# First coefficient rows loaded apart, and a reordered tail, in a token MLP, attention and routed FFN kernel

### What is the reference?

```python
feats = abs(byte_ids / 127.5 - 1)                  # [16, 1024], the same in all 64 columns, since cos^2 + sin^2 = 1
h = feats @ W1 + b1                                # W1 [64, 128]
h = layernorm(h) * ln_g + ln_b
h = gelu(h) @ W2 + b2                              # [16, 1024, 64]
n = layernorm(h)
h = h + softmax(n @ n.T / sqrt(64)) @ n            # per batch of 1024 tokens
f = relu(layernorm(h) @ Wi.T + bi)                 # [.., 128]; 64 groups of 256 tokens, each with one of 16 experts
for l in range(2):
    f = relu(f @ Ws[l].T + bs[l] + f @ Wr[l, e].T + br[l, e] + f)
out = h + f @ Wo.T + bo
```

### Which lines change?

It does six things. The bias row's product waits for its own load and goes to a bank of its own, and VectorE folds the two rows one after the other. `load_rows` takes a range of steps: the first step's rows are loaded ahead of the others' with a semaphore of their own, and TensorE waits for the others only in step 1, where the projection of batch 0 now stands ahead of that wait; two runs of filler products are shorter. GpSimd's `widen(0)` in the last turn waits until the second-layer inputs of batch 13 are split. In the tail, ScalarE's square for batch 15 stands ahead of the relus of batch 13 and its root between them, and VectorE's `ctx_out(B1)` ahead of `result(B - 4, ...)`. TensorE's `outer_end(1)` stands ahead of the transposes of batch 14. Two of the last four stores are issued by ScalarE.

```diff
@@ -48,10 +48,10 @@
 ROWS = 2 * PARTS * PARTS
 EPS = 1e-5
 TINY = 1e-30
-PREP_FOLD = 5
+PREP_FOLD = 7
 GW_STEPS = 1 + 4 + 2 + 2
-PREP_VAR = 18
-PREP_PARTS = 25
+PREP_VAR = 20
+PREP_PARTS = 27
 ENTRY = 4 * H + 2
 WI_SCALE = 64.0
 Y_SCALE = 1024.0
@@ -194,7 +194,7 @@
         staging = stage[:, :].rearrange("p (e r) -> p e r", r=EROW)
         scratch = nc.dram_tensor("mlp_rows", [ROWS, B * T], F16, kind="Internal").ap()
 
-        s_load = {k: sem(f"s_load_{k}") for k in ("w1", "rows", "x", "w2", "ln_b", "route", "ffn", "table")}
+        s_load = {k: sem(f"s_load_{k}") for k in ("w1", "b1", "rows", "first", "x", "w2", "ln_b", "route", "ffn", "table")}
         s_ident = sem("s_ident")
         s_ones = sem("s_ones")
         s_warm = sem("s_warm")
@@ -298,14 +298,15 @@
             eng.dma_start(scratch.rearrange("(c n) (p f) -> c p n f", c=PARTS, f=P)[copy],
                           mr_part[:, :, :, :].rearrange("p n k f -> p (n k) f")).then_inc(s_scratch, 16)
 
-        def load_rows(eng, quads):
-
-
-            eng.wait_ge(s_scratch, 32)
-            eng.wait_ge(s_zero, 1)
+        def load_rows(eng, quads, steps, there):
+
+
             for quad in quads:
                 tokens = scratch.rearrange("r (u k t) -> k r u t", k=QUADS, t=HALF)
-                eng.dma_start(mlp_x[quad * P // QUADS:(quad + 1) * P // QUADS:P // QUADS // ROWS, :, :], tokens[quad]).then_inc(s_rows, 16)
+                eng.dma_start(mlp_x[quad * P // QUADS:(quad + 1) * P // QUADS:P // QUADS // ROWS, steps, :],
+                              tokens[quad][:, steps, :]).then_inc(there, 16)
+
+        FIRST, LATER = slice(0, 1), slice(1, B // 2)
 
         def by_place(part):
 
@@ -341,6 +342,11 @@
 
             return by_half(ap)[:, :, 2 * n:2 * n + 2, :]
 
+        def store_side(eng, n, f):
+
+            eng.dma_start(out[B1, (4 * f + 2 * n) * P:(4 * f + 2 * n + 2) * P, :].rearrange("(k p) d -> p k d", p=P),
+                          by_half(y_out[:, Q1, :])[:, f, 2 * n:2 * n + 2, :]).then_inc(end["store"], 16)
+
         def by_parity(ap):
 
             return ap[:, :].rearrange("p (j f t) -> p f j t", f=2, t=P)
@@ -356,14 +362,17 @@
         @block.sync
         def _(sp):
             sp.dma_start(w1_sb[:, :], w1).then_inc(s_load["w1"], 16)
-            sp.dma_start(b1_sb[:, :], b1).then_inc(s_load["w1"], 16)
+            sp.dma_start(b1_sb[:, :], b1).then_inc(s_load["b1"], 16)
             sp.dma_start(mask_sb[:, :, :], row_mask).then_inc(s_load["rows"], 16)
             sp.dma_start(w2_sb[:, :], w2).then_inc(s_load["w2"], 16)
             sp.dma_start(b2_sb[:, :], b2x2).then_inc(s_load["w2"], 16)
 
             sp.wait_ge(s_prep, PREP_PARTS)
             store_rows(sp, 0)
-            load_rows(sp, (0, 1))
+            sp.wait_ge(s_scratch, 32)
+            sp.wait_ge(s_zero, 1)
+            load_rows(sp, (0, 1), FIRST, s_load["first"])
+            load_rows(sp, (0, 1), LATER, s_rows)
 
             def turned(b, q):
 
@@ -447,9 +456,7 @@
             store(B2, Q2)
             for n in range(2):
                 sp.wait_ge(end["out"], n + 1)
-                for f in range(2):
-                    sp.dma_start(out[B1, (4 * f + 2 * n) * P:(4 * f + 2 * n + 2) * P, :].rearrange("(k p) d -> p k d", p=P),
-                                 by_half(y_out[:, Q1, :])[:, f, 2 * n:2 * n + 2, :]).then_inc(end["store"], 16)
+                store_side(sp, n, 0)
             sp.wait_ge(end["store"], 64)
             for q in range(2):
                 sp.wait_ge(s_store[q], 16 * (B // 2 - q))
@@ -551,6 +558,8 @@
                     rstd(1, n2, i - 1)
                     low_y(i - 1)
                 if last:
+
+                    wait(pool, s_h2_lo, NG * B2)
                     widen(0)
                 if has(2):
                     rstd(0, n1, i + 2)
@@ -573,10 +582,11 @@
                               start=True, stop=True)
 
 
-            pe.wait_ge(s_load["w1"], 32)
+            pe.wait_ge(s_load["w1"], 16)
             pe.wait_ge(s_ones, 1)
             pe.matmul(ps_a[:, 0:H], ones[:, :], w1_sb[:, :], start=True, stop=True).then_inc(s_usum, 1)
-            pe.matmul(ps_a[:, H:2 * H], ones[0:1, :], b1_sb[:, :], start=True, stop=True).then_inc(s_usum, 1)
+            pe.wait_ge(s_load["b1"], 16)
+            pe.matmul(ps_b[:, 0:H], ones[0:1, :], b1_sb[:, :], start=True, stop=True).then_inc(s_usum, 1)
 
             pe.wait_ge(s_ident, 4)
             keep_awake(36, ps_c[:, :])
@@ -587,9 +597,9 @@
                     m = pe.matmul(ps_b[:, 0:H], mask16[:, t, :], gw_part[:, n, v, :],
                                   start=(t == 0), stop=(t == 2 * PARTS - 1))
             m.then_inc(s_gw_rows, 1)
-            keep_awake(14, ps_c[:, :])
+            keep_awake(11, ps_c[:, :])
             pe.wait_ge(s_gw_rows, 2)
-            pe.wait_ge(s_rows, 16 * QUADS)
+            pe.wait_ge(s_load["first"], 16 * QUADS)
             pe.wait_ge(s_load["w2"], 32)
 
             def scores(i, q, g):
@@ -607,9 +617,21 @@
                                           queries[f][:, f * HALF:(f + 1) * HALF], start=(n == 0), stop=(n == 2))
                     m.then_inc(s_score, 1)
 
+            def project(u, e):
+                b = 2 * (u - 1) + e
+                wait(pe, s_gelu, b + 1)
+                wait(pe, s_ht[e], u - 1)
+                for f in range(2):
+                    m = pe.matmul(hid[e][f * D:(f + 1) * D, :], w2_sb[:, :],
+                                  probs[:, b % 4, f * HALF:(f + 1) * HALF], start=True, stop=True)
+                m.then_inc(s_w2, 1)
+
             def mlp_step(u):
 
 
+                if u == 1:
+                    project(1, 0)
+                    pe.wait_ge(s_rows, 16 * QUADS)
                 if u < STEPS:
                     wait(pe, s_gelu, 2 * u)
                     for e in range(2):
@@ -619,7 +641,7 @@
                                           start=True, stop=True)
                         m.then_inc(s_hid, 1)
                 if u == 0:
-                    keep_awake(10, ps_c[:, :])
+                    keep_awake(5, ps_c[:, :])
                 if u >= 2:
                     for e in range(2):
                         b = 2 * (u - 2) + e
@@ -634,13 +656,8 @@
                     scores(0, 0, 0)
                 if 1 <= u <= STEPS:
                     for e in range(2):
-                        b = 2 * (u - 1) + e
-                        wait(pe, s_gelu, b + 1)
-                        wait(pe, s_ht[e], u - 1)
-                        for f in range(2):
-                            m = pe.matmul(hid[e][f * D:(f + 1) * D, :], w2_sb[:, :],
-                                          probs[:, b % 4, f * HALF:(f + 1) * HALF], start=True, stop=True)
-                        m.then_inc(s_w2, 1)
+                        if u > 1 or e == 1:
+                            project(u, e)
 
             for u in range(STEPS + 1):
                 mlp_step(u)
@@ -845,8 +862,8 @@
                 m.then_inc(end["wo"], 1)
 
             outer_end(0)
+            outer_end(1)
             y_transposes(B2, bank[0])
-            outer_end(1)
             for n in range(2):
                 pe.wait_ge(end["y"], n + 1)
                 for j in (2 * n, 2 * n + 1):
@@ -872,9 +889,12 @@
             act.activation(warm[:, 0:1], eps_sb[:, 0:1], ACT.Gelu).then_inc(s_warm, 1)
             act.wait_ge(s_prep, PREP_PARTS)
             store_rows(act, 1)
-            load_rows(act, (2, 3))
+            act.wait_ge(s_scratch, 32)
+            act.wait_ge(s_zero, 1)
+            load_rows(act, (2, 3), FIRST, s_load["first"])
             act.wait_ge(s_gw_rows, 1)
             act.activation(mlp_w[:, :], ps_b[:, 0:H], ACT.Identity).then_inc(s_gw_rows, 1)
+            load_rows(act, (2, 3), LATER, s_rows)
             act.wait_ge(s_load["ln_b"], 16)
             act.wait_ge(s_load["w2"], 32)
 
@@ -995,14 +1015,15 @@
             inner_relus(B2)
 
             wait(act, s_wo, B3)
+            square(n2, ysq, B1)
             for g in range(NG):
                 if g == 2:
-                    square(n2, ysq, B1)
+                    act.wait_ge(n2["ssq"], B)
+                    act.wait_ge(n2["norm"], B1)
+                    act.activation(lnstat[:, 1, 1, :], lnstat[:, 1, 0, :], ACT.Sqrt, bias=eps_sb[:, 0:1])\
+                       .then_inc(end["std"], 1)
                 act.wait_ge(s_l2, 2 * B3 + g // 2 + 1)
                 relu(h3[:, group(g)], group_bank(bank[0:2], g), wsel[:, Q3, g, 4 * H + 1:4 * H + 2].bitcast(F32), s_h3)
-            act.wait_ge(n2["ssq"], B)
-            act.wait_ge(n2["norm"], B1)
-            act.activation(lnstat[:, 1, 1, :], lnstat[:, 1, 0, :], ACT.Sqrt, bias=eps_sb[:, 0:1]).then_inc(end["std"], 1)
             act.wait_ge(s_wide_sum, 1)
             act.wait_ge(s_h2_lo, NG * B2)
             for g in range(NG):
@@ -1031,6 +1052,9 @@
                 act.wait_ge(end["wo"], n + 1)
```

(15 more changed lines are left out.)

### What did one profiled run look like?

One profiled execution on the slowest core, in us unless ns is written; L12 is line 12 of the kernel. 1 busy time (PEld: TensorE's weight loads), 2 busy tenths in 40 slices (PEclk: granted clock), 3 DMA queues, 4 the chain that ended last, 5 costly groups with the idle time before them and its releaser, 6 DMA issues.

```text
span 347.4 us, 7271 instructions
## 1 busy us (share of the span) xinstructions
PE 337.0 (97%) x2122; PEld 149.5 (43%) x2122; DVE 263.8 (76%) x448; ACT 254.5 (73%) x495; POOL 159.6 (46%) x161
## 2 busy tenths in 40 slices
PE   6989999999999999999999999999999999999895
PEld 2433442323444444444544444444444444444463
DVE  7869959537667888788878887878788877755753
ACT  1268795767777878797978778787878787877572
POOL 4202320174554555556563747273736383635410
PEclk9999999999999999999999999999999999999999
DMA  5400230135335546464645454546464667557304
GB/s 175 151 20 3 59 64 0 28 92 156 120 95 147 105 126 148 115 149 114 153 106 151 111 152 111 161 91 182 91 180 86 176 89 178 143 188 205 64 0 91
DMA packets 76682, 39.74 MB, mean 114 GB/s; under 512 B 65686, under 2 KB 66264, under 8 KB 76536
## 3 DMA queue, kind: packets, MB, share of 16 engines
q1 hardware_dynamic: 74916, 36.85, 42.8%
q0 software_dynamic: 192, 2.25, 1.8%
q10 hardware_dynamic: 1556, 0.43, 0.6%
HBM read 2.74 MB, written 4.46 MB: 21 GB/s over the span
## 4 chain that ended last, share of the span: by engine, by line
PE 91%; DVE 3%; ACT 2%; issue 2%; DMA 0%; SPq 0%; DVEq 0%; ACTq 0%
PE ps_o L656 32%; PE ps_s L606 25%; PE ps_c L572 5%; PE ps_c L719 3%; PE ps_a L684 3%; PE ps_c L664 3%; PE ps_a L702 3%; PE ps_a L705 2%; PE ps_a L703 2%; PE ps_b L702 2%; PE ps_b L703 2%; PE ps_b L705 2%; ACT probs L894 1%; PE ps_o L641 1%; PE ps_a L641 1%
## 5 line engine op out<-in xcount | busy, mean ns | idle before, releaser
L914 ACT ACTIVATE probs<-ps_s 128x1024 f32<-128x1024 f32 x128 | 130.5, 1035 | 10.8 <-PE ps_s L606 8.3
L656 PE MATMUL ps_o<-probs,xn 128*64 128x512 f32 x512 | 118.0, 599 | 0.0
L606 PE MATMUL ps_s<-lo_hi,hi_lo 64*128 64x512 f16 x256 | 76.7, 378 | 0.0
L606 PE MATMUL ps_s<-hi_lo,lo_hi 64*128 64x512 f16 x256 | 75.9, 378 | 0.0
L656 PEld LDWEIGHTS ps_o<-probs,xn 128*64 128x64 f32 x512 | 33.5, 136 | 66.6 <-issue 55.1
L501 POOL TENSOR_TENSOR lnstat<-lnstat,minus_half 128x8 f32<-128x8 f32 x31 | 60.7, 1957 | 2.4
L1216 DVE TENSOR_TENSOR h_lo<-h,h_hi 128x512 fp32r<-128x512 f32 x56 | 47.2, 843 | 5.8
L507 POOL TENSOR_TENSOR hl<-xn,hl 128x512 f16<-128x512 f32 x16 | 18.6, 1165 | 68.7 <-DVE hl L1192 68.7
L606 PE MATMUL ps_s<-hi_lo 64*128 64x512 f16 x128 | 48.1, 376 | 0.0
L606 PE MATMUL ps_s<-lo_hi 64*128 64x512 f16 x128 | 48.1, 376 | 0.0
L1211 DVE CAST h_hi<-h 128x512 fp32r<-128x512 f32 x56 | 32.6, 582 | 16.8 <-ACT h L937 16.8
(11 more groups left out here) (209 smaller groups left out, 637.2 us busy)
## 6 DMA issues: line engine op xcount, KB each, us to landing
wsel<-table SPq DMA_DIRECT2D x56, 257.0 KB, 2.3
lo_hi<-hi_lo SPq DMA_DIRECT2D x32, 128.0 KB, 2.3
out_h<-y_out SPq DMA_DIRECT2D x15, 256.0 KB, 2.6
stage<-in_experts POOLq DMA_DIRECT2D x1, 2064.0 KB, 8.0
wide<-table SPq DMA_DIRECT2D x8, 257.0 KB, 2.4
hi_lo<-hl SPq DMA_TRANSPOSE x16, 3.0
out_h<-y_out SPq DMA_DIRECT2D x4, 64.0 KB, 1.9
yn_t<-hl SPq DMA_TRANSPOSE x15, 3.1
```

Of the source, the lines that this page charges most:

```text
L606: m = pe.matmul(ps_s[:, c % 2, f * HALF:(f + 1) * HALF], keys[f][:, c * P:(c + 1) * P], queries[f][:, f * HALF:(f + 1) * HALF], start=(n = ...
L656: m = pe.matmul(ps_o[f * D:(f + 1) * D, :], xn[:, q, c * D:(c + 1) * D], probs[:, c, f * HALF:(f + 1) * HALF], start=(c == 0), stop=(c == ...
L914: act.activation(probs[:, c, :], ps_s[:, c % 2, :], ACT.Exp, scale=float(D) ** -0.5, accum_out=denom[:, q, c:c + 1]).then_inc(s_exp, 1)
```

### What were the times without the change?

| what | us |
|---|---|
| time, median of 3 runs | 349.26 (349.23 to 349.36) |
| profiled execution, its time / its span | 349.56 / 347.4 |
| PE busy | 337.0 (97%) |
| DVE busy | 263.8 (76%) |
| ACT busy | 254.5 (73%) |
| POOL busy | 159.6 (46%) |
| chain that ended last: PE / DVE / ACT | 91% / 3% / 2% |
| cast of h into its high part (L1211), mean of 56 | 0.582 |

### What happened to the run time?

The edit hardly moved the run time (-0.2%).

The changed kernel takes 348.50 us (median of 14 runs, 348.20 to 348.99) against 349.24 us (14 runs, 348.83 to 349.69) for the kernel before: a ratio of 0.998, with a 95% interval of 0.9972 to 0.9988. That is 0.74 us, where 2.9 was forecast, and outside the range given. The two profiled executions lie further apart than the medians, 348.20 against 349.56 us, so a single pair of traces is not to be read closer than some tenths of a microsecond.

A forecast was written before the change was run, and what follows sets the result against it. The prediction took TensorE to set the loop's pace (chain of waits 91% PE), with savings at both ends arriving whole: 2.0 + 0.2 + 0.7 = 2.9 us off 349.26, giving 346.4 us, 8 in 10 between 345.3 and 347.7.

The forecast's parts named there:

- The start: Ahead of the loop: first pair's rows loaded apart and shorter filler start the MLP about 2.0 us earlier, inherited by the loop.
- Filler products and the granted clock: First two MLP steps: fewer filler products let TensorE's clock fall, doubling 3.3 us each, to 353.0 us; slower 0.02.
- Holding back GpSimd's sum: Tail: VectorE's splits end about 1.6 us sooner without GpSimd's sum beside the cast; last context's transposes 0.9 us earlier.
- ScalarE's square ahead of the relus: Tail: ScalarE idles for the square's input before its two relus, eating about 0.7 of the 0.9 us, leaving 0.2.
- The reordered last transposes: End of the tail, on TensorE: the new order gives nothing.
- Two queues for the last stores: Kernel's end: last four stores, issued one behind another in 1.96 us, go two and two, saving about 0.7 us.

### Why the forecast of 346.4 us was wrong

**Main cause.** The change bought 1.72 us at the start and lost about 1 us of it in its own tail, where a gain of 0.9 us had been forecast: with the start alone changed, the kernel took 347.62 us against 348.50 for the full change. Two reorderings cost 1.78 us together, and the rest of the tail gave back 0.80. The larger of the two is ScalarE's: with its square and root put back behind the relus, the full change took 347.55 us (-1.79 us to the kernel before instead of -0.74). The other is TensorE's last transposes.

**The start, forecast at 2.0 us: right, a little large.** The forecast took the first MLP step's rows to land at 17.4 us and the others near 20.2, just in time. The first hidden product started at 17.66 instead of 19.65 and the second 1.89 us earlier than before; the other rows, near 20.4, held it up by about 0.1 us behind the GELUs that it needs as well. By the last turn TensorE's first-layer products lead by 1.77 us (318.39 against 320.16), and the time shows 1.72. The loop, bound by TensorE (busy for 97% of the span), passed nearly all of the gain on.

**Filler products and the granted clock, the forecast's way to a slower kernel: did not happen.** The page of the changed kernel shows TensorE's granted clock at 0.9 or more of full speed in all 40 slices, and its first 42 us, taken in stretches of 2 to 6 us, show 1.00 in each.

**Holding back GpSimd's sum: right.** Forecast: 0.9 us earlier transposes. VectorE's two casts took 0.43 and 0.42 us instead of 1.50 and 1.27; the second had stood beside another addition of GpSimd's, which was pushed back together with the sum. The last context's transposes gained 0.82 us on TensorE's own lead (2.59 - 1.77).

**ScalarE's square ahead of the relus, forecast to cost 0.7 of those 0.9 us: the mechanism was right, the size too small.** The forecast counted the wait for the square's input, but not that the root was moved as well, ahead of the last two relus. TensorE's output product of batch 13 needs those, and was drawn out from 1.08 to 2.06 us. In the trace the 0.82 us turned into a loss of 0.14 by the time that TensorE transposes batch 15's normalised tokens (lead 1.63 after 1.77). Putting the order back was worth 1.05 us. Of this the root is about 0.2 us, as the last two relus begin behind it at 328.95 instead of behind the first two at 328.74; that is read from the trace, and no run parts the square from the root. The square and the root themselves came no earlier for the move: 327.36 and 328.74 with it, 327.43 and 328.81 without it.

**The reordered last transposes, forecast to give nothing: wrong, they cost 0.58 us.** The forecast gave no reason for putting them at nothing. The last batch's additions indeed stay put (342.30 and 342.31 us for the last of them in either order), but batch 14's result, 256 KB, is stored from those transposes. Its store was delayed by 0.65 us, and the end of the transfers moved with it (345.45 against 344.8 us). With those transposes put back alone the kernel took 348.02 us.

**Two queues for the last stores, forecast at 0.7 us: wrong, 0.04 us in the time.** The forecast took the last four stores, 1.96 us of issues one behind another, for bound by their issue. With one queue instead of two the last issue ended 1.05 us later and the time was 348.64 us, the same as the full change. The 16 DMA engines were busy for 0.98 to 1.06 of the time at about 214 GB/s, so earlier issues mostly queued up behind batch 14's 256 KB: from issue to landing a quarter took 2.7 to 2.8 us with two queues and 2.0 with one. The Trainium skill says in "DMA: Bandwidth & Descriptors", section "Issuing engines are not separate DMA queues", that issuing from several engines saves only the sequencers' time. The trace agrees, with 1.05 us saved on the issue and 0.04 us (0.74 - 0.70) on the kernel. The issue was not wholly without effect: from the issue of batch 14's store to the end of the transfers it took 3.4 us in every kernel with two queues, and 3.5 to 3.6 in those with one, the kernel before among them.

**The sum.** Forecast: 2.0 + 0.2 + 0.7 = 2.9. Measured: 1.72 for the start, 0.80 for the held sum, the copy order and the second queue together, and -1.78 for the two orders: 0.74 us. With both orders put back the kernel took 346.73 us, 2.52 us faster than before; the two orders are what separates the change from about the gain that was forecast. Of the 2.2 us that are missing from the forecast, the queues account for 0.66 (0.7 - 0.04), the last transposes for 0.58, ScalarE's order for 0.35 (1.05 - 0.7) and the start for 0.28 (2.0 - 1.72); the last 0.3 or so no run assigns.

What stays open: the copy ahead of the sum was put back only on top of the two orders, where it was worth 0.19 us (346.54 us), within the intervals. The held sum was not put back by itself, and one store queue was timed against two only with batch 14's transposes in their new place. And the transfers of the two profiled executions end some 1.1 us apart, the medians 0.74; the profiled executions themselves differ by 1.36, so part of that is the spread from run to run.

### What carries over to other kernels?

At the end of a kernel, add up the bytes still to be stored and ask when their transfer can begin: if the DMA engines are full from there on, the first large store matters more than the last issue (here 0.58 us against 0.04). Before an operation is moved forward on an in-order engine, look at what its input waits for: if that comes no sooner, the move only holds up what stood before it, and here another engine waited for that. The gain in front of a loop bound by one engine arrived nearly whole here (1.72 of the 1.89 us by which the second hidden product came earlier), but each step of the tail needed its own sum.

### What did the runs show of the hardware that was not expected?

VectorE's cast from SBUF to SBUF does not slow down in proportion beside GpSimd, it nearly stands still. It took 0.43 us alone, and 1.44 us with GpSimd's sum running, of which 0.29 lay behind the sum's end; so about 0.14 us of its work (0.43 - 0.29) was done in the 1.15 us before that. The mean of 0.582 us over all 56 casts hides this. VectorE's copy and addition that take an input from PSUM were not held up: in the changed kernel they took 0.69 and 0.68 us wholly beside the same sum. The Trainium skill describes the cause in "SBUF — State Buffer", section "Who interferes with whom": a port pair shared by VectorE and GpSimd is held for a whole instruction. The trace agrees for the cast, with those 0.29 us behind the sum's end. It agrees too for an addition with two SBUF inputs, which took 1.12 instead of 0.69 us beside GpSimd's addition.

The results are stored in small packets: all 2,128 of the last stretch are under 512 bytes (a token's row is 64 numbers of 4 bytes). With all 16 DMA engines busy they moved 512 KB at about 214 GB/s, so at that rate the last two batches' results need 2.45 us from the first transfer to the last. With all stores on one queue they took 2.6 to 2.7 us.
